# Dequantising the second group's four FFN weight chunks between the norms of the last two token blocks

## The diff under test

Chunks 4 to 7 are those of the second group. Their dequantisation (VectorE), cast (ScalarE) and, for chunk 4, the subtraction (GpSimd) get other places in the engines' lists. No operation is added or taken away, and the order of the loads is the same. On VectorE chunk 4 moves from after the norm of block 3 to after the norm of block 2; chunk 5 goes ahead of the z evictions of step 2; chunk 6 to after the norm of block 3; chunk 7 ahead of the z evictions of step 3. On GpSimd only chunk 4 moves, to between the low halves of the blocks 2 and 3, ahead of the store of the token statistics.

```diff
@@ gpsimd
             for b in range(2, 4):
                 for kt in range(0, 8, 2):
                     h_lo(b, kt)
+                if b == 2:
+                    dq_lo(4)
             gpsimd.wait_ge(rst, 4)
...
             for dc in range(4, 4 * NFB):
-                dq_lo(dc)
+                if dc > 4:
+                    dq_lo(dc)
@@ vector
                 if n == 0:
                     h_all(1)
                     dequant(3)
+                if n == 2:
+                    dequant(5)
                 if n == 3:
-                    dequant(5)
+                    dequant(7)
                 if 4 <= n and n + 4 < 4 * NFB:
                     dequant(n + 4)
...
-                    if n == 3 and j in (1, 3):
-                        dequant(6 + j // 2)
                 if n in (1, 2):
                     h_all(n + 1)
+                if n == 1:
+                    dequant(4)
                 if n == 2:
-                    dequant(4)
+                    dequant(6)
@@ scalar
                 y_act(n)
+                if n == 2:
+                    dq_hi(5)
                 if n < 3:
                     for kt in range(8):
                         h_hi(n + 1, kt)
                 if n == 0:
                     dq_hi(3)
+                if n == 1:
+                    dq_hi(4)
                 if n == 2:
-                    dq_hi(4)
+                    dq_hi(6)
                 if n == 3:
-                    for dc in (5, 6, 7):
-                        dq_hi(dc)
+                    dq_hi(7)
```

## What the kernel has to compute

```python
xn = _layernorm(x)
s  = _L0_attn_ref(xn, Wq, Wk, Wv, Wo)
# _L0_ffn_ref(xn, ...):
h  = _layernorm(xn) * ln_gamma + ln_beta
w1 = (fc1_q - 128) * fc1_scales        # 1024 x 4096, one scale per 128 rows
y  = silu(h @ w1 + fc1_bias)
w2 = (fc2_q - 128) * fc2_scales        # 4096 x 1024
z  = y @ w2 + fc2_bias
g  = silu(xn + 0.5 * z)
return x + s * g
```

## Baseline

| | before |
|---|---|
| median time | 2325.09 us |
| profiled execution: its own time, span of its slowest core | 2324.12 us, 2322.6 us |
| TensorE (PE) busy | 2244.2 us (97%) |
| VectorE (DVE) busy | 890.3 us (38%) |
| ScalarE (ACT) busy | 464.9 us (20%) |
| GpSimd (POOL) busy | 302.3 us (13%) |
| share of TensorE in the chain that ended last | 90% |

### Its profile

How to read it: one execution, slowest core, us unless ns; L and a number is a source line. 1 busy time by engine, 2 the same in 40 slices (tenths; PEclk the granted TensorE clock), 3 DMA queues, 4 the chain that set the end, 5 groups by cost and what they waited for, 6 DMA issues and landing times.

```text
span 2322.6 us, 31848 instructions; the slowest of 8 cores (2313.0 to 2322.6 us)
## 1 busy us (share of the span) xinstructions
PE 2244.2 (97%) x12112; PEld 1188.9 (51%) x12112; DVE 890.3 (38%) x1553; ACT 464.9 (20%) x704; POOL 302.3 (13%) x166
## 2 busy tenths in 40 slices
PE   3879999999999999999999999999999999999998
PEld 2434444444444444444444445766766766775444
DVE  6834444444444443444434332233233233234111
ACT  2312211112111221112211111222222212222210
POOL 2111111110111111111111110000001001011222
PEclk9989999999999999999999999999999999999999
DMA  7033332222333223322222154011001001016552
GB/s 239 19 33 96 72 70 62 67 67 72 73 73 82 57 71 73 82 73 58 70 64 55 37 159 168 10 43 36 10 33 51 10 33 51 29 44 188 163 153 84
DMA packets 62036, 170.08 MB, mean 73 GB/s; under 512 B 6336, under 2 KB 6592, under 8 KB 61888
## 3 DMA queue, kind: packets, MB, share of 16 engines
q1 hardware_dynamic: 57632, 159.63, 25.6%
q10 hardware_dynamic: 4160, 8.39, 1.0%
q0 software_dynamic: 96, 0.02, 0.1%
HBM read 135.49 MB, written 32.52 MB: 72 GB/s over the span
## 4 chain that ended last, share of the span: by engine, by line
PE 90%; DVE 3%; DMA 2%; ACT 1%; issue 1%; DVEq 1%; SPq 0%; POOL 0%; ACTq 0%; POOLq 0%
PE PS L926 27%; PE PS L928 27%; PE PS L927 27%; PE PS L1026 3%; PE PS L1033 2%; DMA RW<-s 2%; PE PS L990 2%; PE PS L1010 1%; PE PS L998 1%; DVE RH L531 1%; DMA mask<-maskw 1%; DVE RH L608 1%; DVE RH L614 1%; ACT RH L823 0%; ACT RH L821 0%
## 5 line engine op out<-in xcount | busy, mean ns | idle before, releaser
L926 PE MATMUL PS<-RX,RW 128*128 128x512 bf16 x1792 | 681.5, 380 | 0.1
L927 PE MATMUL PS<-RX,RW 128*128 128x512 bf16 x1792 | 681.2, 380 | 0.0
L928 PE MATMUL PS<-RX,RW 128*128 128x512 bf16 x1792 | 681.0, 380 | 0.1
L926 PE MATMUL PS<-RW 128*128 128x512 bf16 x1024 | 390.3, 381 | 22.0 <-DVE RH L568 22.0
L928 PE MATMUL PS<-RW 128*128 128x512 bf16 x1024 | 390.3, 381 | 0.0
L927 PE MATMUL PS<-RW 128*128 128x512 bf16 x1024 | 390.3, 381 | 0.0
L571 DVE TENSOR_TENSOR RH<-PS,RH 128x512 f32<-128x512 f32 x480 | 316.0, 686 | 123.5 <-PE PS L928 113.4
L559 DVE TENSOR_TENSOR RW<-RW 128x512 bf16<-128x512 f32 x128 | 89.1, 698 | 558.7 <-ACT RW L801 554.3
L928 PEld LDWEIGHTS PS<-RX,RW 128*128 128x128 bf16 x1792 | 175.7, 98 | 212.8 <-issue 2.4
L926 PEld LDWEIGHTS PS<-RX,RW 128*128 128x128 bf16 x1792 | 175.9, 98 | 199.3 <-issue 3.1
L927 PEld LDWEIGHTS PS<-RX,RW 128*128 128x128 bf16 x1792 | 175.8, 98 | 198.5 <-issue 2.2
(11 more groups left out here) (82 smaller groups left out, 1527.7 us busy)
## 6 DMA issues: line engine op xcount, KB each, us to landing
RW<-s SPq DMA_DIRECT2D x64, 512.0 KB, 6.7
RW<-fc1q SPq DMA_DIRECT2D x32, 512.0 KB, 5.5
RW<-fc2q SPq DMA_DIRECT2D x32, 512.0 KB, 5.4
RW<-xt SPq DMA_DIRECT2D x16, 512.0 KB, 7.0
xn_sc<-RW SPq DMA_DIRECT2D x16, 512.0 KB, 3.7
RX<-xn_sc SPq DMA_DIRECT2D x4, 2048.0 KB, 10.4
z_sc<-RH ACTq DMA_DIRECT2D x4, 2048.0 KB, 8.4
o_sc<-RH SPq DMA_DIRECT2D x28, 256.0 KB, 2.0
```

Source lines behind the costliest of these rows:

```text
L926: tensor.matmul(out, lh, rh_, start=start, stop=False)
L927: tensor.matmul(out, lh, rl, start=False, stop=False)
L928: return tensor.matmul(out, ll, rh_, start=False, stop=stop)
```

## On the chip

Slower: a run takes 0.62% more time than it did.

| | before | after |
|---|---|---|
| median time | 2325.04 us (4 runs) | 2340.09 us (4 runs) |
| ratio to before, 95% interval | | 1.0062, 1.0043 to 1.0082 |
| profiled execution: its own time, span of its slowest core | 2324.12 us, 2322.6 us (core 1) | 2338.49 us, 2336.9 us (core 4) |
| spans of the eight cores, mean | 2319.3 us | 2334.2 us |
| TensorE waits on VectorE's eviction of z, from 60 us (before: to 240 us, after: to 260 us) | 22.0 us, longest 13.0 | 39.4 us, longest 30.5 |

The changed kernel is slower by 0.6%, 13 to 15 us.

The account below looks back on a forecast made before the run. TensorE was taken to lack PSUM room, held up by VectorE's in-order evictions. Y of step 5 begins near 203 us instead of 192.4, so about 10 us are lost and not regained: 2335 us, range 2328 to 2340.

Parts of the forecast that it names:

- The store of the statistics holds up the load that follows it: Before the change, chunk 6's load, issued at 136.92 us behind GpSimd's statistics store of 130.88 us, took 36.4 us because of it.
- The load that meets the store becomes that of chunk 7: Chunk 7's load waits for chunk 5's low half, behind the store in GpSimd's list; chunk 6's load goes out before it.
- The two dequantisations between the norms delay the last norm by about 2.4 us: On VectorE, two dequantisations of 1.22 us each move between norms, so z of block 2 begins at 143.3 us.
- the landing of chunk 7, "say 174": Chunk 7's weights land at 172 to 176 us, say 174; dequantisation and one eviction bring 176, with TensorE stopped from 148.5.
- a lowered clock: Allowance of 0.5 to 2.5 us on the 26 us of TensorE work left before y of step 5.
- the base: Before-kernel timeline used for the sum: z of block 2 from 140.87 to 151.23 us, y of step 5 at 192.41.
- Nothing gives them back: The about 10 us lost by y of step 5 stay lost, as TensorE is busy 97% of the span.
- That the load might pass the store: Chunk 7's load lands by 148 us, TensorE never stops, y of step 5 begins at 174.5 us; time 2307 us.

## Review

### Why the prediction held, and what in its sum was mis-sized

The forecast was 2335 us, about 10 us of loss; 13 to 15 were measured. Its mechanism is the one that the runs show, and two of its sizes were too small. The main cause of the loss is the place of one entry in VectorE's list. The change sends chunk 7's load out right behind a store of statistics that holds the DMA up, and puts the dequantisation that waits for this load ahead of every z eviction of step 3. TensorE then fills its four PSUM banks for z and stops for 30.5 us (28.5 to 30.5 on the eight cores), where before it had two stalls of 13.0 and 2.7 us. With that dequantisation put behind the evictions, and all else as changed, the time is 1.0002 of the kernel before instead of 1.0063. That is a balance and not the removal of every cost: the load is still late, and the delay of the last norm is still there.

**The store of the statistics holds up the load that follows it: right, and shown.** The forecast took this from the order of events alone. How 4-byte pieces do it is not shown. With the same bytes stored in runs of 64 bytes instead of 4, the store lands in 1.8 us instead of 30.5 and the loads behind it in about 4 us instead of 34; the changed kernel falls to 0.9922 and the kernel before to 0.9899 of the kernel before. So the slow store cost the kernel before 1.0% and the changed one 1.4%.

**The load that meets the store becomes that of chunk 7: right.** In the profile after, chunk 7's load is issued at 141.40 us, 4.9 us after the store, and lands just before 179.09 us.

**The two dequantisations between the norms delay the last norm by about 2.4 us: right in size here, too small as the order's own price.** Counted from the first silu of step 1 (ScalarE's first work on y of that step) on the profiled core, z of block 2 began 140.87 - 77.45 = 63.4 us later before, and 145.32 - 79.25 = 66.1 us later after: 2.7 us (2.8 in the mean of the cores). Part of it was not in the forecast: the last low half of the last norm (VectorE) took 2.49 us instead of 0.69, and TensorE waited 0.4 us for it (the last section). Without the slow store the same change of order costs 5.3 us, and z of block 2 begins 4.6 us later (68.1 against 63.5 us, mean of the cores); there the low half took 3.56 us and TensorE waited up to 1.4 us for it. What else makes 4.6 of 2.4 was not isolated.

**Mis-sized: the landing of chunk 7, "say 174".** It was 179.1 us, and TensorE came back at 181.1 instead of 176, so that its stall was 30.5 us and not 27.5. On the profiled cores the delay from the store's issue to the dequantisation that waits for the load hardly changed: 42.5 us before (130.88 to 173.35), 42.6 after (136.49 to 179.09); over the eight cores it was 36.7 to 42.5 us before and 40.7 to 42.6 after. The forecast had the store leave 2.4 us later than before, at 130.9 + 2.4 = 133.3. By the 42.5 us of before alone it should then have said 133.3 + 42.5 = 175.8; it took 174. The rest is that the store left at 136.5 and not at 133.3: 1.8 us because the profiled core had reached step 1 later (79.25 against 77.45 us), 1.4 us for what the norm lost besides. Y of step 5 was to begin near 203 us and began at 208.65. The forecast's 0.5 to 2.5 us for a lowered clock was right: after the stall eight matmuls started about 0.42 us apart instead of 0.22, which is 1.6 us.

**Mis-sized: the base.** The sum used the profiled core of before, the slowest. The table gives the mean over the eight cores of the time at which the first silu of a step begins.

| step | 1 | 2 | 3 | 4 | 5 |
|---|---|---|---|---|---|
| before, us | 77.9 | 111.0 | 136.9 | 178.6 | 196.1 |
| after, us | 77.8 | 112.1 | 142.3 | 192.0 | 212.8 |
| after minus before | -0.1 | 1.0 | 5.4 | 13.4 | 16.7 |

The differences are taken before rounding. The loss builds up from step 2 to step 5; the 5.4 us of step 3 are more than the 2.8 us that TensorE had lost there, because ScalarE's cast of chunk 6 now stands ahead of that silu. From step 1 to step 5 the cores of before took 114.8 to 121.1 us, those of after 134.2 to 136.8: some cores had lost less to the store before, and all lose the full stall now. The whole is 135.0 - 118.2 = 16.8 us, of which 135.0 - 104.7 = 30.3 us go with the slow store in the changed kernel and 118.2 - 100.1 = 18.1 us in the kernel before (104.7 and 100.1 us are the same interval with the 64-byte store). Those two were measured on another chip, where the kernel before took 4 us more; there the fast store took 23.7 us off its time, so 18.1 is too small for that chip.

**"Nothing gives them back": right as far as the FFN goes.** The mean span grew by 2334.2 - 2319.3 = 14.9 us, 1.9 us less than 16.8. From the silu of step 5 to that of step 63, the last, every core of both kernels took 1201.8 us: nothing came back there. From there to the end it was 921.5 us before and 919.7 after; in the five other traces it took 920.6 to 921.9 us, 920.6 of them in the changed kernel taken again, so much of the 1.8 us may be no more than scatter.

**That the load might pass the store** was the strongest way to no loss, worth 2307 us by the forecast. It did not happen. With the store made fast the changed kernel took 2310.8 us on a chip where the kernel before took 2329, about 18 us less, as that forecast had it (2307 against 2325).

### What to carry to other kernels

When an entry that may wait for memory is moved in an in-order list, look at what stands behind it: an entry that only prepares a later step should follow the evictions that the next matmuls need, as moving one such entry was worth 14 us here. Moving work to an earlier place does not take a slow transfer out of the way; it decides which load meets it, so ask of every load whose trigger you move what was issued just before it. A store of 16 KB in 4-byte pieces can be the dearest thing in its stage: here it cost 1.0 to 1.4% of the whole kernel. It is worth trying to turn the layout elsewhere, so that the store has longer runs; what the turning costs was not measured, as the 64-byte store here left it out.

### What the runs showed of the hardware

**A small store can close the DMA for everything behind it.** 16 KB in 4-byte pieces took 30.5 us to land on one core, and 1.0 MB of load behind it 34 us, while the core moved 6 to 9 GB/s; in 64-byte pieces 1.8 us and about 4 us. The Trainium skill's page "DMA: Bandwidth & Descriptors" (Specifications) says that a transfer below 512 bytes makes the engine read, modify and write; the same page (Queues, rings and completion order) says that each DMA engine takes its queues in turn, a packet at a time. The traces agree that queues share the engines, since the store and the loads are on different queues; but pieces of 64 bytes, too, are under 512, and were fast here, so the size of that limit does not explain the difference by itself.

**TensorE stood still with no releaser named.** In the run with chunk 7 behind the evictions, repeated, seven of the eight cores show such a wait, 2.2 to 14.0 us long; no core of the kernels with the 64-byte store shows one from 140 to 200 us. On core 3 the wait of 11.55 us ended at 183.65 us, and the DMA view from 181 to 183.6 us shows the queue of instructions:

```profile
q8 instruction: 1, 0.02, 2.2%
```

No such packet is listed from 150 to 180 us. The Trainium skill's page "Runtime: NRT & Kernel Launch" (Instruction fetch mechanics) says that an engine's instructions are fetched by DMA in blocks of 16 KiB, which fits the 0.02 MB of this packet. The other cores bear it out. On all seven the wait stands before the same matmul, the first of the fourth tile of z of step 3, and on six of them it ends 1.2 to 1.5 us after such a packet has landed, whenever that is (on core 3, 182.11 and 183.65 us). On core 0, which has no such wait, the packet had landed at 149.2 us. Core 1, with the shortest wait, does not fit: its packet landed 5.5 us before the wait ended. Nor is a packet listed near the further waits of 1.7 to 4.4 us that three cores show at other places when the same kernel was first taken. So on most cores TensorE's own instructions probably came late, behind the same store; no run isolates it. The time did not suffer, as TensorE would have waited for the evictions instead.

**VectorE and GpSimd hold each other up.** VectorE's subtraction for the last low half takes 0.69 us before, on all eight cores, and 2.48 to 2.50 after. On the profiled core it ran from 136.85 to 139.34 us, while GpSimd was issuing the store (136.49 to 138.93). The issuing alone is not the reason: before, too, the subtraction began 0.37 us after the issue did (131.25 and 130.88 us) and took 0.69:

```profile
131.25 0.69 DVE L537 TENSOR_TENSOR RX<-RH,RX 128x512 bf16<-128x512 f32 x1 [0.81 <-ACT RX L777]
```

What differs is that GpSimd's subtraction for chunk 5 now follows the issue without a wait, at 138.95 us. VectorE's next operation, the dequantisation of chunk 6, took 3.15 us instead of 1.22, from 139.27 to 142.42 us (both operations, after):

```profile
136.85 2.49 DVE L540 TENSOR_TENSOR RX<-RH,RX 128x512 bf16<-128x512 f32 x1 [0.81 <-ACT RX L782]
139.27 3.15 DVE L553 SCALAR_TENSOR_TENSOR RW<-RW 128x1024 f32<-128x1024 int32 x1
```

GpSimd's subtraction for chunk 5 ended at 141.33 us, and 142.42 - 1.22 = 141.20, as if the dequantisation had begun only then. The Trainium skill's page "SBUF — State Buffer" (SBUF: two separate sides) says that the two engines share a pair of ports as an exclusive lock, taken by a VectorE operation with two SBUF inputs against a GpSimd operation that reads SBUF; the numbers of the dequantisation agree. Those of the low half do not by their recorded starts, since it began 2.1 us before GpSimd's subtraction and was long all the same; why stays open.

**The clock during the stall.** TensorE's granted clock is 1.00 until 150 us, while it works, and 0.50 (1.2 of 2.4 GHz) from 160 to 180 us, while it stands still. Its first matmul after the stall takes 0.58 us instead of 0.38, and the matmuls start 0.42 us apart until 184.5 us, then 0.22.
